# Attention on one core: value products in six runs, projection in quarters, and combining ahead of the row maxima

## The edit

Value products of a pair come in six runs (columns 0, 1, 2, 3, then 4 and 5, then 6 and 7), each with both banks in a row. From column 4 on two columns share a buffer of exponentials. The projection of the pair three ahead comes in four quarters, in columns 4 to 7. The side products use two banks in place of four. The turning of the last pair's sums moves from the end of its pair into column 0 of the next one, into the bank of the sums themselves; VectorE combines ahead of all row maxima. In the first stage the turned tokens are written in place, and normed tokens are stored for the scatter, so that GpSimd no longer norms them; its clears are spread over the pairs.

```diff
-SIDE = {0: (0, 1, 0, 0), 1: (1, 1, 2, 1), 2: (1, 1, 1, 1), 3: (1, 1, 1, 1), 4: (1, 1, 2, 2), 5: (1, 1, 0, 1),
-        6: (1, 0, 0, 0)}
-WIDE_FROM = sum(sum(SIDE.get(c, ())) for c in range(QB // 2))
-WIDE_TO = WIDE_FROM + 8
-BANK = [(m - WIDE_FROM) % 4 if WIDE_FROM <= m < WIDE_TO else m % 2 for m in range(NPART)]
-PROJECT_AT = 6
+SIDE = {0: (0, 2, 1), 1: (0, 1, 0), 2: (2, 2, 0), 3: (2, 2, 0), 4: (2, 0, 2), 5: (2, 0, 2), 6: (2, 0, 2)}
+VALUES = {1: (0,), 2: (1,), 3: (2,), 4: (3,), 6: (4, 5), 7: (6, 7)}
+PROJECT = {4: (0, 0), 5: (0, 1), 6: (1, 0), 7: (1, 1)}
+LOW_AT = NPART - 4
...
+    def probs_at(c, h):
+
+        if c < QB // 2:
+            return (2 * c + h) % NP, c * P, S
+        return (c // 2 - 2) * 2 + h, c * P - GRP * (c % 2), S - GRP * (c % 2)
...
         def turn_out(n):
             pe.wait_ge(o_copied, n + 1)
-
-            if isinstance(n, int) and n == NPAIR - 1:
-                pe.wait_ge(ob_done, n)
-            else:
-                pe.wait_ge(max_turned, n + 2)
             for i in range(QB):
-                last = nc.tensor.transpose(ps_x[:, i * P:(i + 1) * P], o_raw[:, i * P:(i + 1) * P], ident[:])
+                last = nc.tensor.transpose(ps_o[:, i * P:(i + 1) * P], o_raw[:, i * P:(i + 1) * P], ident[:])
...
             for c in range(QB):
-                after = SIDE.get(c, (0, 0, 0, 0))
-                for h in range(2):
-                    score(n, p, c, h)
-                    some(after[h])
-                if c == PROJECT_AT and projects:
-                    project(n + 3, 0, range(0, DC // 2))
-                if c > 0:
-                    for bank in range(2):
-                        value(n, p, c - 1, bank)
-                        some(after[2 + bank])
-            if sides:
-                turn_max(n + 1, (p + 1) % NB)
-            if projects:
-                project(n + 3, 0, range(DC // 2, DC))
-            value(n, p, QB - 1, 1)
-            if projects:
-                project(n + 3, 1)
-            turn_out(n)
+                before, behind, last = SIDE.get(c, (0, 0, 0))
+                some(before)
+                score(n, p, c, 0)
+                score(n, p, c, 1)
+                some(behind)
+                if c == 0 and turns:
+                    turn_out(n - 1)
+                if c in PROJECT and projects:
+                    half, part = PROJECT[c]
+                    project(n + 3, half, range(part * DC // 2, (part + 1) * DC // 2))
+                some(last)
+                for v in VALUES.get(c, ()):
+                    value(n, p, v)
+                if c == 6 and sides:
+                    turn_max(n + 1, (p + 1) % NB)
...
         def step(n, p, sides=True, projects=True, turns=True):
 
-            if turns:
+            if sides and turns:
                 combine(n - 1)
+            for m in range(NPART if sides else 0):
+                side_maxima(n + 1, (p + 1) % NB, m)
+                if m == LOW_AT - 1 and projects:
+                    low_part(n + 3, 0)
             if sides:
-                for m in range(NPART):
-                    side_maxima(n + 1, (p + 1) % NB, m)
                 join_maxima(n + 1, (p + 1) % NB)
                 negate_max(n + 1)
+            elif turns:
+                combine(n - 1)
+            if projects:
+                low_part(n + 3, 1)
             copy_out(n)
-            if projects:
-                low_part(n + 3, 0)
-                low_part(n + 3, 1)
```

More of the change, by code:

```diff
@@ L72, in build @@
     slot_out = nc.dram_tensor("slot_results", (NROW, D), F32, kind="Internal").ap()
+    xn_dram = nc.dram_tensor("tokens_normed", (T, D), F32, kind="Internal").ap()
     with ExitStack() as whole:
@@ L100, in build @@
         x_tiles = x.rearrange("b (g t p) d -> (b g) p t d", p=P, t=GT)
-        x_rows = x.rearrange("b (t p) d -> (b t) p d", p=P)
+        xn_rows = xn_dram.rearrange("(t p) d -> t p d", p=P)
         out_tiles = out.rearrange("b (g t p) d -> (b g) p t d", p=P, t=GT)
@@ L115, in build @@
                     project_tokens(nc, ctx, x_tiles, (lq1, lk1, lq2, lk2), wvT, wr, xT, v_all, scores_r, ident,
-                                   lam_sum, rms_eps, wqk, pair_weights, mean_std)
+                                   lam_sum, rms_eps, wqk, pair_weights, mean_std,
+                                   xn_dram.rearrange("(g t p) d -> g p t d", p=P, t=GT))
                 with ExitStack() as ctx:
@@ L121, in build @@
                           (woT, we1, we3, we2, ws1, ws3, ws2), w_raw, wo_raw, raw_loaded, wo_loaded, xg, xg_loaded,
-                          o_free, x_rows, mean_std, rows, slots, scattered,
+                          o_free, xn_rows, rows, slots, scattered,
                           blank, padded)
@@ L130, in project_tokens @@
 def project_tokens(nc, ctx, x_tiles, lams, wvT, wr, xT, v_all, scores_r, ident, lam_sum, rms_eps, wqk,
-                   pair_weights, mean_std):
+                   pair_weights, mean_std, xn_tiles):
     sb = lambda n, s, d=F32: ctx.enter_context(nc.sbuf_tensor(n, s, d))
@@ L140, in project_tokens @@
     std = sb("std", [P, NT])
-    turned = sb("turned", [P, 2, 2, DC, GRP], F32R)
     wv_raw = sb("wv_raw", [P, DC, NV])
@@ L159, in project_tokens @@
         "xt_in_psum", "hi_done", "lo_done", "v_in_psum", "v_copied", "r_copied"))
-    kept = [sem(f"kept{i}") for i in range(2)]
+    xn_saved = [sem(f"xn_saved{i}") for i in range(2)]
     lam_a, lam_b = sem("lam_a"), sem("lam_b")
@@ L170, in group @@
         def group(g, p, loads=True):
+            sp.wait_ge(xn_done, g + 1)
             if loads:
[L173 to L179, removed]
+                sp.dma_start(x_in[:, p], x_tiles[g + 2]).then_inc(x_loaded[p], 16)
+            sp.dma_start(xn_tiles[g], xn[:, p]).then_inc(xn_saved[p], 16)
         for g in range(2):
@@ L194, in _ @@
         for p in range(2):
-            sp.wait_ge(kept[p], 16 * (NG // 2))
+            sp.wait_ge(xn_saved[p], 16 * (NG // 2))
     @block.gpsimd
@@ L220, in normalise @@
             dve.wait_ge(rstd_done, g + 1)
-            if not (isinstance(g, int) and g < 2):
+            if g >= 2:
                 dve.wait_ge(xt_in_psum, g - 1)
+                dve.wait_ge(xn_saved[p], 16 * (g // 2))
             for t in range(GT):
@@ L230, in low_part @@
             dve.wait_ge(hi_done, g + 1)
-            nc.vector.tensor_tensor(turned[:, p, 1], ps_t[p][:], turned[:, p, 0].bitcast(F32), ALU.subtract
+            nc.vector.tensor_tensor(xT[:, 1, :, g * GRP:(g + 1) * GRP], ps_t[p][:],
+                                    xT[:, 0, :, g * GRP:(g + 1) * GRP].bitcast(F32), ALU.subtract
                                     ).then_inc(lo_done, 1)
@@ L278, in high_part @@
             act.wait_ge(xt_in_psum, g + 1)
-            if not isinstance(g, int) or g >= 2:
-                act.wait_ge(kept[p], 16 * (g // 2))
-            nc.scalar.activation(turned[:, p, 0], ps_t[p][:], ACT.Copy).then_inc(hi_done, 1)
+            nc.scalar.activation(xT[:, 0, :, g * GRP:(g + 1) * GRP], ps_t[p][:], ACT.Copy).then_inc(hi_done, 1)
         def values_out(g):
@@ L327, in values @@
             for t in range(GT):
-                cols = slice(t * P, (t + 1) * P)
+                cols = slice(g * GRP + t * P, g * GRP + (t + 1) * P)
                 n = 0
@@ L332, in values @@
                         n += 1
-                        last = nc.tensor.matmul(ps_v[:, t, 0:NV], turned[:, p, a, c, cols], b[:, c, :],
+                        last = nc.tensor.matmul(ps_v[:, t, 0:NV], xT[:, a, c, cols], b[:, c, :],
                                                 start=(n == 1), stop=(n == 3 * DC))
@@ L519, in attention @@
 def attention(nc, ctx, wqk, pair_weights, xT, xT_dram, v_all, ident, lam_sum, o_dram,
-              late_weights, w_late, wo_late, raw_loaded, wo_loaded, xg, xg_loaded, o_free, x_rows, mean_std,
+              late_weights, w_late, wo_late, raw_loaded, wo_loaded, xg, xg_loaded, o_free, xn_rows,
               rows, slots, scattered, blank, padded):
@@ L549, in attention @@
     token_rows = sb("token_rows", [P, NB, TOP_K], I32)
-    token_norm = sb("token_norm", [P, NB, 2])
     ps_s = [ctx.enter_context(nc.psum_tensor(f"ps_s{i}", [P, S], F32)) for i in range(2)]
@@ L564, in attention @@
     token_loaded = [sem(f"token_loaded{i}") for i in range(NB)]
-    norm_ready, token_ready, token_seen = sem("norm_ready"), sem("token_ready"), sem("token_seen")
+    token_ready, token_seen = sem("token_ready"), sem("token_seen")
     part_seen, exp_seen = sem("part_seen"), sem("exp_seen")
@@ L577, in bank_of, with probs_free @@
     def bank_of(n, m):
-        return m % 4 if isinstance(n, int) and n == 0 else BANK[m]
+        return m % 4 if n == 0 else m % 2
     def part_bank(n, m):
         bank = bank_of(n, m)
-        if bank >= 2 and isinstance(n, int) and n == 0:
+        if bank >= 2:
             return ps_o[:, (bank - 2) * GRP:(bank - 1) * GRP]
-        return ps_x[:, bank * GRP:(bank + 1) * GRP] if bank < 2 else ps_s[bank - 2][:, 0:GRP]
```

(79 more changed lines are left out.)

## The program it belongs to

```python
xn = _layernorm(x)
q, k, v = (split_heads(xn @ w.T) for w in (wq, wk, wv))     # q and k: two halves per head
scores = q @ k.T / sqrt(dh) + causal
attn = softmax(scores)                                      # 16 maps per batch
attn = attn[:, :nh] - attn[:, nh:] * lmbda
out = attn @ v
o = rms_norm(out, groups of 4 values) * (1 - L_INIT)
return x + o @ wo.T + moe(xn)
```

## The kernel as it stood

| | |
|---|---|
| time, median of 3 | 1404.77 us (1404.41 to 1407.04) |
| profiled execution | 1405.63 us, span 1403.9 us |
| busy over the span | PE 89%, PEld 58%, DVE 63%, ACT 44%, POOL 38% |
| 400 to 600 us, attention | PE 195.53, DVE 129.48, ACT 85.32, POOL 92.66 of 200 us; granted clock 1.00 |
| L929 rounding of a projected half | 597 ns on ScalarE |
| L1003 copy of the sums | 1224 ns on VectorE |
| L815 waits of PE for L1016 (o_b) in 400 to 600 us | 3.6 us, 8 times |
| L856 waits of PE for the cut (L718) in 800 to 946 us | 4.1 us, 5 times |

### Profiler output for the unedited kernel

One profiled execution on the slowest core, in us unless ns is written; L12 is line 12 of the kernel. 1 busy time (PEld: TensorE's weight loads), 2 busy tenths in 40 slices (PEclk: granted clock), 3 DMA queues, 4 the chain that ended last, 5 costly groups with the idle time before them and its releaser, 6 DMA issues. The chain is left out here.

```text
span 1403.9 us, 22717 instructions
## 1 busy us (share of the span) xinstructions
PE 1256.4 (89%) x6756; PEld 808.4 (58%) x6756; DVE 879.1 (63%) x2312; ACT 612.0 (44%) x1061; POOL 534.7 (38%) x993
## 2 busy tenths in 40 slices
PE   5537999999999999999999999893899999999994
PEld 4424454454454454544544544441798999888884
DVE  7675666666666666666666666544455555478875
ACT  3203444444444444343444444345466566444441
POOL 0011444544544544534444444553000000277775
PEclk9857999999999999999999999986899999999997
DMA  7516335345344344354353353367354555346663
GB/s 224 208 26 158 87 98 134 86 106 128 88 112 119 91 112 115 95 120 103 98 124 99 95 134 84 110 211 232 113 169 155 188 175 173 122 160 226 219 230 102
DMA packets 155781, 190.55 MB, mean 136 GB/s; under 512 B 50192, under 2 KB 111120, under 8 KB 154640
## 3 DMA queue, kind: packets, MB, share of 16 engines
q1 hardware_dynamic: 142608, 153.44, 39.8%
q0 software_dynamic: 13056, 35.67, 7.8%
HBM read 73.43 MB, written 56.62 MB: 93 GB/s over the span
## 5 line engine op out<-in xcount | busy, mean ns | idle before, releaser
L936 ACT ACTIVATE probs<-ps_s 128x512 f32<-128x512 f32 (+7 forms) x512 | 308.8, 649 | 404.8 <-PE ps_s L839 367.1
L856 PE MATMUL ps_o<-probs,v_ones 128*64 128x512 f32 (+3 forms) x1536 | 333.9, 514 | 6.0 <-POOL probs L718 6.0
L985 DVE CUSTOM_DVE_ANT_0 masked_part<-ps_x,mask 128x384 bf16<-128x384 f32 (+2 forms) x442 | 219.1, 497 | 150.8 <-PE ps_x L815 142.2
L718 POOL TENSOR_SCALAR_AFFINE_SELECT probs<-probs 128x128 f32<-128x128 f32 x512 | 147.8, 293 | 405.5 <-ACT probs L936 400.2
L815 PE MATMUL ps_x<-stack 96*128 96x512 f32 (+1 forms) x632 | 239.3, 398 | 17.6 <-DVE o_b L1016 12.9
L815 PEld LDWEIGHTS ps_x<-stack 96*128 96x128 f32 x632 | 115.1, 190 | 233.2 <-DVE part_max L985 139.4
L1203 POOL DMA_INDIRECT picked<-slot_results,rows x128 | 133.3, 1041 | 297.4 <-DMA slot_results<-ys 254.4
L839 PE MATMUL ps_s<-stack 97*128 97x512 f32 (+3 forms) x768 | 237.2, 372 | 5.0 <-issue 2.2
L839 PEld LDWEIGHTS ps_s<-stack 97*128 97x128 f32 x768 | 132.3, 193 | 57.9 <-issue 20.9
L988 DVE TENSOR_REDUCE part_max<-ps_x 128x1 f32<-128x512 f32 x190 | 131.1, 690 | 51.1 <-PE ps_x L815 51.1
L747 POOL DMA_INDIRECT slot_tokens<-token,token_rows x128 | 129.5, 1012 | 49.2 <-issue 48.8
(11 more groups left out here) (192 smaller groups left out, 2131.9 us busy)
## 6 DMA issues: line engine op xcount, KB each, us to landing
stack<-qk_hi SPq DMA_DIRECT2D x256, 128.0 KB
xs<-slot_tokens SPq DMA_DIRECT2D x72, 256.0 KB, 2.9
slot_results<-ys SPq DMA_DIRECT2D x72, 256.0 KB, 2.0
stack<-qk_lo SPq DMA_DIRECT2D x128, 128.0 KB
xT<-turned SPq DMA_DIRECT2D x8, 1024.0 KB, 5.3
tokens_turned<-xT SPq DMA_DIRECT2D x32, 256.0 KB, 2.7
xg<-tokens_turned SPq DMA_DIRECT2D x8, 1024.0 KB, 7.1
x_in<-in_L_attn_x SPq DMA_DIRECT2D x8, 512.0 KB, 5.3
```

Source lines behind the costliest of these rows:

```text
L718: pool.affine_select(out=probs[:, at, c * P:(c + 1) * P], in_=probs[:, at, c * P:(c + 1) * P], compare_op=ALU.is_ge, fill=0.0, base=0, pat ...
L856: last = nc.tensor.matmul(ps_o[h * 64:(h + 1) * 64, q0:q1], v_ones[:, p, c, :], probs[:, (2 * c + h) % NP, q0:q1], start=(c == 0), stop=(c ...
L936: nc.scalar.activation(probs[:, s % NP, c * P:S], ps_s[h][:, c * P:S], ACT.Exp, scale=SCALE).then_inc(exped, 1)
L985: nc.vector.tensor_tensor_reduce(masked_part[:, m % 4, 0:width], part, mask[:, GRP - width:GRP], 1.0, -3e38, ALU.add, ALU.max, out).then_i ...
```

## Measured

The edit cost 2.3% of the run time.

The changed kernel takes 1436.79 us (median of 4, 1434.93 to 1439.57) against 1404.74 us before; the ratio is 1.0228 with a 95% interval of 1.0213 to 1.0243. It is 32 us slower, outside the predicted range, where a gain of 9 us was forecast as likeliest.

What follows compares the result with a forecast made beforehand. TensorE was taken to bound the attention stage: 68 us gained by joined value runs, 59 us lost to idle and fewer side banks, net minus 9, and minus 2 for clears: likeliest 1396 us, range 1370 to 1428, chance of faster 0.52.

Steps and rivals of the forecast that it cites:

- What bounds the stage: Attention stage: TensorE bounds it, busy 195.5 of 200 us, about 25.9 us per pair of heads; only its order and waits count.
- The gain from joined value runs: Value products in six runs per pair, not twelve: about 0.37 us saved each, 2.2 us a pair, 68 us over 31 pairs.
- The idle stretch behind the turning: Projection's end to third side product: TensorE idle rises from 1.0 to 2.5 us, 1.5 us more per pair.
- Fewer side banks: Two banks for side scores instead of four, four sides back to back in columns 5 and 6: 0.4 us more per pair.
- the two large terms nearly cancel: Whole kernel: 68 us gained by joined runs against 59 us lost to idle and fewer banks, net minus 9 us.
- the clock: TensorE in the attention stage was taken at the full granted clock; the sum has no term for a fall.
- The way to the other side: Joined runs save only 0.2 us each, side products wait 0.5 us more per pair: near 1430 us; chance of slower 0.38.
- Work off the path: GpSimd's lighter work and the lost copy of turned tokens lie off TensorE's path, except in the last pairs.
- the clears: Last pairs: clears held TensorE for at most 4.1 us before; 2 us of gain forecast.

## Looking back

### Why the prediction was wrong

The prediction was 1396 us, between 1370 and 1428: in each pair a gain of 2.2 us was set against a loss of 1.9. The kernel took 1436.79 us.

The main cause of the 32 us is one wait: the third side product stands directly behind the turning of the sums, and needs a row maximum which the vector engine takes only after combining. TensorE idles there for 1.48 us in every pair, where 0.44 us of idle stood before, and in seven pairs its clock falls to half behind it. With two row maxima taken ahead of combining, and nothing else changed, the kernel took 1372.39 us in place of 1436.79: 64 us, and 33 us less than the kernel before the change. The prediction had named this wait; it failed in what it set against it, and in the clock.

- **What bounds the stage.** The prediction said that only TensorE's order and its waits count. This held as far as it goes: with two maxima first, with the third side product behind the scores, and with four value runs cut again on top of the two maxima, the pair took 25.11, 26.04 and 26.49 us, and the kernel 1372.39, 1402.09 and 1416.02. But TensorE's clock counts too, and the prediction took it as full.
- **The gain from joined value runs.** Predicted: 0.37 us for each joined run, 2.2 us a pair. Four runs cut again made the pair 1.38 us longer, 0.27 of it by a new wait; that is 0.28 a cut, and an estimated 1.7 us for six if the two that were not cut again are like these. The mechanism was right, as a cut does cost time, but the term was too large by a quarter by this run, and by a third in the changed kernel itself, where TensorE's pair without the shown waits fell by 1.4 us. What takes the other 0.3 stays open.
- **The idle stretch behind the turning.** Predicted: from 1.0 to 2.5 us of idle between the projection's end and the third side product, 1.5 more per pair. Measured: from 0.44 to 1.94 us, which is 0.46 ahead of the first scores and 1.48 at the side product, so 1.5 more. The rise was right and so was its reason; both ends were 0.56 too high, which cancels by luck. That the 0.46 ended with the placing of the row maxima, and not with the copy of the sums, was not foreseen.
- **Fewer side banks.** Predicted as 0.4 us and sized too low: in column 6 TensorE waits 0.67 us for a row maximum in every pair.
- **The step that failed: "the two large terms nearly cancel", net minus 9 us.** The shown waits of a pair rose from 0.44 to 2.60 us, by 2.2 (predicted 1.9), and the rest of TensorE's pair fell from 25.53 to 24.10 us, by 1.4 (predicted 2.2). Of the miss of 1.0 us a pair, 0.8 is the gain of the joined runs and the rest the side banks. So an undisturbed pair is 0.73 us longer, 22 us over 30 pairs, where 9 us of gain were forecast.
- **The step that was left out: the clock.** The idle stretch had a price beyond its own length, which the sum put at nothing. In seven pairs ahead of 890 us the granted clock fell to half a few us behind it, and these pairs took 28.39 us in the mean in place of 26.70: 12 of the 32 us. With useless products in the stretch, and the order of everything else kept, no such pair was left and the kernel took 1419.60 us, 17 us less. That lies inside the predicted range, though still above the 1404.74 us of the kernel before.
- **The way to the other side.** The prediction's strongest one ended near 1430 us, by runs that save only 0.2 us and side products that wait 0.5 us more for their bank. That the time came out within 7 us of it is luck: a cut cost 0.28, the bank wait was 0.67, and more than a third of the loss is the clock.
- **Work off the path.** GpSimd's lighter work and the first stage moved nothing that shows: the first turning starts at 154.35 us after and at 155.43 before, and with the same first stage at 154.31 to 156.86 in the other runs. In the last pairs 2 us were forecast from the clears. TensorE's waits for the causal cut fell from 6.0 to 1.3 us over the span, which fits; the clears were not tried apart. The last interval between turnings fell by 4.15 us, but not by the clears alone: before, the clock stood at 0.50 from 938 to 944 us in it, and after at 0.53 from 970 to 972 us.

Why the half clock struck seven pairs and not the others, whose idle stretch is as long, stays open. The DMA traffic does not tell them apart: in the 3 us from the turning on, its share is 0.83 to 0.95 in the seven and 0.72 to 0.96 in the others.

### What to carry to other kernels

When an engine's result frees a buffer that another engine waits for, follow the other engine's program from that result backwards: a long piece of its work placed ahead of it becomes a wait, unless the waiting engine has work of its own in front. Here 1.2 us of combining ahead of two short row maxima cost 64 us over the kernel; with the combining left where it was, the scores of one column put in front of the waiting product gave back 35 of them. Gains and losses that nearly cancel should each be sized again before the sign is trusted; and an idle stretch on TensorE can cost clock as well as its own length, here 12 us in seven pairs.

### What the hardware showed beyond what was expected

In seven of the pairs the granted clock fell from 1.00 to 0.50 a few us behind a stretch of 1.48 us without a product, at a time when TensorE was busy again; a value run of 1024 columns then took 3.56 in place of 1.94 us. With 0.42 us of idle at the same place, or with the stretch filled, no pair ahead of 890 us showed it. In the last pairs the clock falls without this wait too: in the kernel before to 0.52 from 912 to 914 us, behind waits of 0.88 and 1.33 us, and with two maxima first to 0.50 from 878 to 880. Adding six useless products a pair to the engine that bounds the stage made the changed kernel 17 us faster.
